# Layer 1 feed-forward: ternary products in float32r, each float32 value split into two parts

## What was changed

The weights get float32r copies, `up_whole` and `down_whole`. GpSimd makes them in this stage, three copies for each block (two of up and gate, one of down), those of block 0 ahead of the power, the others behind it. TensorE waits for a block's copies (`w_whole`).

Each float32 operand that isn't a weight is split in two float32r parts: a rounded one and the rest, v - rounded(v). For the normalised input ScalarE's copy out of `ps_x` now writes `x_high`, and VectorE makes `x_rest`. For `hidden` ScalarE makes `hid_high` and VectorE `hid_rest`, once a block. Every product is then done twice, with the rounded part and with the rest, into the same sum. `down` runs two blocks behind (LAG = 2), and waits once for each part.

```diff
+        HID, LAG = 3, 2
+        x_high, x_rest = (st.sb(s, [P, KD, T], F32R) for s in ("x_high", "x_rest"))
+        hid_high, hid_rest = (st.sb(s, [P, HID, T], F32R) for s in ("hid_high", "hid_rest"))
+        up_whole, down_whole = st.sb("up_whole", [P, KD, 2, HK, P], F32R), st.sb("down_whole", [P, HK, D], F32R)
...
             def _(pool):
+                def whole(b):
+                    for k in range(KD):
+                        nc.gpsimd.tensor_copy(up_whole[:, k, :, b, :], up_of(b)[:, k])
+                    nc.gpsimd.tensor_copy(down_whole[:, b, :], downT[:, b, :]).then_inc(w_whole, 1)
+
+                whole(0)
                 row_norm.power(nc, env, pool)
+                for b in range(1, HK):
+                    whole(b)
...
                 def down(b):
-                    pe.wait_ge(hidden_made, b + 1)
+                    pe.wait_ge(hid_rounded, b + 1)
                     for n in range(NT):
-                        ins = nc.tensor.matmul(ps_y[:, n, 0:D], hidden[:, b % DEPTH, n * P:(n + 1) * P], downT[:, b, :], start=(b == 0), stop=(b == HK - 1))
+                        nc.tensor.matmul(ps_y[:, n, 0:D], hid_high[:, b % HID, n * P:(n + 1) * P], down_whole[:, b, :], start=(b == 0), stop=False)
+                    pe.wait_ge(hid_split, b + 1)
+                    for n in range(NT):
+                        ins = nc.tensor.matmul(ps_y[:, n, 0:D], hid_rest[:, b % HID, n * P:(n + 1) * P], down_whole[:, b, :], start=False, stop=(b == HK - 1))
...
                         for k in range(KD):
-                            ins = nc.tensor.matmul(ps[:, b % DEPTH, 0:T], upT[:, k, first + b * P:first + (b + 1) * P], xT[:, k, :], start=(k == 0), stop=(k == KD - 1))
+                            nc.tensor.matmul(ps[:, b % DEPTH, 0:T], up_whole[:, k, j, b, :], x_high[:, k, :], start=(k == 0), stop=False)
+                        if b == 0 and j == 0:
+                            pe.wait_ge(x_split, 1)
+                        for k in range(KD):
+                            ins = nc.tensor.matmul(ps[:, b % DEPTH, 0:T], up_whole[:, k, j, b, :], x_rest[:, k, :], start=False, stop=(k == KD - 1))
                         ins.then_inc(done, 1)
-                    if b > 0:
-                        down(b - 1)
-                down(HK - 1)
+                    if b >= LAG:
+                        down(b - LAG)
+                for b in range(HK - LAG, HK):
+                    down(b)
...
+                def round_hidden(b):
+                    act.wait_ge(hidden_made, b + 1)
+                    if b >= HID:
+                        act.wait_ge(down_made, b - HID + 1)
+                    nc.scalar.copy(hid_high[:, b % HID, :], hidden[:, b % DEPTH, :]).then_inc(hid_rounded, 1)
+
+                silu(0)
+                for b in range(HK):
+                    if b + 1 < HK:
+                        silu(b + 1)
+                    round_hidden(b)
...
+                def split_hidden(b):
+                    dve.wait_ge(hid_rounded, b + 1)
+                    if b >= HID:
+                        dve.wait_ge(down_made, b - HID + 1)
+                    nc.vector.tensor_tensor(hid_rest[:, b % HID, :], hidden[:, b % DEPTH, :], hid_high[:, b % HID, :].bitcast(F32), ALU.subtract).then_inc(hid_split, 1)
+
+                gate(0)
+                for b in range(HK):
+                    if b + 1 < HK:
+                        gate(b + 1)
+                    split_hidden(b)
```

More of the change, by code:

```diff
@@ L19 @@
 F16 = mybir.dt.float16
+F32R = mybir.dt.float32r
 U16 = mybir.dt.uint16
@@ L1733, in l1_ffn @@
         ps_x = st.ps("ps_x", [P, NT, KD, P])
-        names = ("scale_made", "xh_made", "x_turned", "x_copied", "up_made", "gate_made", "silu_made", "hidden_made", "down_made", "added")
-        scale_made, xh_made, x_turned, x_copied, up_made, gate_made, silu_made, hidden_made, down_made, added = (st.sem(s) for s in names)
+        names = ("scale_made", "xh_made", "x_turned", "x_rounded", "x_split", "w_whole", "up_made", "gate_made", "silu_made", "hidden_made", "hid_rounded", "hid_split",
+                 "down_made", "added")
+        (scale_made, xh_made, x_turned, x_rounded, x_split, w_whole, up_made, gate_made, silu_made, hidden_made, hid_rounded, hid_split,
+         down_made, added) = (st.sem(s) for s in names)
+        up_of = lambda b: upT[:].rearrange("p k (j b h) -> p k j b h", j=2, h=P)[:, :, :, b, :]
         with st.block() as block:
@@ L1757, in _ @@
                 ins.then_inc(x_turned, 1)
-                pe.wait_ge(x_copied, 1)
+                pe.wait_ge(x_rounded, 1)
                 for b in range(HK):
-                    for first, ps, read, done in ((0, ps_up, silu_made, up_made), (H, ps_gate, hidden_made, gate_made)):
+                    pe.wait_ge(w_whole, b + 1)
+                    for j, ps, read, done in ((0, ps_up, silu_made, up_made), (1, ps_gate, hidden_made, gate_made)):
                         if b >= DEPTH:
@@ L1772, in _, with silu @@
                 act.wait_ge(x_turned, 1)
-                nc.scalar.copy(xT[:].rearrange("p k (n t) -> p n k t", t=P), ps_x[:]).then_inc(x_copied, 1)
-                for b in range(HK):
+                nc.scalar.copy(x_high[:].rearrange("p k (n t) -> p n k t", t=P), ps_x[:]).then_inc(x_rounded, 1)
+                def silu(b):
                     act.wait_ge(up_made, b + 1)
@@ L1785, in _, with gate @@
                 nc.vector.tensor_tensor(out_scale[:], gamma[:, 2:3], env.gates[:, 5:6], ALU.mult).then_inc(scale_made, 1)
-                for b in range(HK):
+                dve.wait_ge(x_turned, 1)
+                dve.wait_ge(x_rounded, 1)
+                nc.vector.tensor_tensor(x_rest[:].rearrange("p k (n t) -> p n k t", t=P), ps_x[:], x_high[:].bitcast(F32).rearrange("p k (n t) -> p n k t", t=P),
+                                        ALU.subtract).then_inc(x_split, 1)
+                def gate(b):
                     dve.wait_ge(silu_made, b + 1)
@@ L1789, in _ @@
                     if b >= DEPTH:
[L1791 removed]
+                        dve.wait_ge(hid_rounded, b - DEPTH + 1)
+                        dve.wait_ge(hid_split, b - DEPTH + 1)
                     nc.vector.scalar_tensor_tensor(out=hidden[:, b % DEPTH, :], in0=ps_gate[:, b % DEPTH, 0:T], scalar=gamma[:, 1:2], in1=act_up[:, b % DEPTH, :],
                                                    op0=ALU.mult, op1=ALU.mult).then_inc(hidden_made, 1)
+                def split_hidden(b):
[8 more added lines that the diff above has]
+                    split_hidden(b)
                 dve.wait_ge(scale_made, 1)
```

3 lines of the change are left out of this document (1 added, 2 removed).

## The computation

```python
def ternary_quant(w):
    scale = jnp.mean(jnp.abs(w)) + EPS
    q = jnp.clip(jnp.round(w / scale), -1.0, 1.0) * scale
    return w + jax.lax.stop_gradient(q - w)
wu = ternary_quant(W_up); wg = ternary_quant(W_gate); wd = ternary_quant(W_down)
up = jnp.einsum('bsd,ed->bse', x, wu)          # x: normalised, 256 features
gate = jnp.einsum('bsd,ed->bse', x, wg)        # 1024 hidden features
hidden = jax.nn.silu(up) * gate
return jnp.einsum('bse,de->bsd', hidden, wd)
# x = x + tanh(g_ffn[1]) * the above
```

## Where the time went without the edit

| | |
|---|---|
| time, median of 3 runs | 713.47 us (713.17 to 714.85) |
| span of the profiled execution, slowest core (core 3) | 710.8 us |
| spans of the 8 cores | 694.5 to 710.8 us |
| busy over the span: PE / DVE / ACT / POOL | 548.0 / 474.8 / 377.2 / 42.4 us |
| the stage `l1f`, core 3 | 424.1 to 454.5 us of the span |
| of it, the eight blocks on PE | 430.3 to 453.6 us |

### Its profile

How to read it: one execution, slowest core, us unless ns; L and a number is a source line. 1 busy time by engine, 2 the same in 40 slices (tenths; PEclk the granted TensorE clock), 3 DMA queues, 4 the chain that set the end, 5 groups by cost and what they waited for, 6 DMA issues and landing times. The chain is left out here.

```text
span 710.8 us, 9707 instructions; the slowest of 8 cores (694.5 to 710.8 us)
## 1 busy us (share of the span) xinstructions
PE 548.0 (77%) x3192; PEld 387.2 (54%) x3192; DVE 474.8 (67%) x1176; ACT 377.2 (53%) x838; POOL 42.4 (6%) x70
## 2 busy tenths in 40 slices
PE   1799999976698988999886558877788755386643
PEld 1688889863387776888665247631222222255521
DVE  4577777762288997998664831358888855646456
ACT  6587777751364388635561322258888862313211
POOL 1121221201000000000002000100000000000000
PEclk9999999988899999999999657985555556769976
DMA  8402222205944436433403008108989992000000
GB/s 260 141 1 90 90 90 97 83 0 155 292 141 107 145 92 195 144 90 107 137 11 90 0 2 255 46 0 142 178 156 159 167 149 68 0 0 1 1 1 15
DMA packets 103074, 69.23 MB, mean 97 GB/s; under 512 B 72976, under 2 KB 98672, under 8 KB 101872
## 3 DMA queue, kind: packets, MB, share of 16 engines
q1 hardware_dynamic: 103024, 68.62, 37.8%
HBM read 51.57 MB, written 0.26 MB: 73 GB/s over the span
## 5 line engine op out<-in xcount | busy, mean ns | idle before, releaser
L2002 ACT ACTIVATE l2x_r<-l2x_ps_s,l2x_shift,l2x_q_scale 128x512 int16<-128x512 f32 (+1 forms) x96 | 87.2, 915 | 15.8 <-DVE l2x_shift L2033 14.6
L2017 DVE TENSOR_REDUCE l2x_top<-l2x_ps_s 128x1 f32<-128x512 f32 (+1 forms) x96 | 79.7, 863 | 14.1 <-PE l2x_ps_s L1969 13.6
L1969 PE MATMUL l2x_ps_s<-KT,l2x_QT 64*128 64x512 bf16 x128 | 67.5, 606 | 23.3 <-ACT l2x_r L2002 21.1
L1127 PE MATMUL l0f_ps_y<-l0f_down,l0f_hid 128*128 128x256 f32 (+1 forms) x188 | 51.7, 398 | 10.4 <-DVE l0f_hid L1160 10.0
L317 PE MATMUL l0x_ps<-l0x_w_buf,l0x_xs 128*128 128x256 f32 (+1 forms) x256 | 51.0, 343 | 8.0 <-ACT l0x_xs L446 6.5
L1115 PE MATMUL l0f_ps_g<-HT,l0f_up 128*128 128x256 f32 (+1 forms) x188 | 50.3, 391 | 6.5 <-PEq L998 6.5
L1115 PE MATMUL l0f_ps_u<-HT,l0f_up 128*128 128x256 f32 (+1 forms) x188 | 49.8, 389 | 0.0
L317 PEld LDWEIGHTS l0x_ps<-l0x_w_buf,l0x_xs 128*128 128x128 f32 x256 | 41.4, 200 | 13.9 <-issue 5.7
L1157 DVE TENSOR_TENSOR l0f_half<-l0f_half,l0f_ps_u 128x256 f32<-128x256 f32 (+1 forms) x47 | 19.7, 420 | 35.6 <-ACT l0f_half L1145 17.0
L1115 PEld LDWEIGHTS l0f_ps_g<-HT,l0f_up 128*128 128x128 f32 (+1 forms) x188 | 36.8, 197 | 12.2 <-issue 6.9
L1127 PEld LDWEIGHTS l0f_ps_y<-l0f_down,l0f_hid 128*128 128x128 f32 (+1 forms) x188 | 33.0, 193 | 18.7 <-DVE l0f_hid L1160 13.3
(11 more groups left out here) (465 smaller groups left out, 1131.6 us busy)
## 6 DMA issues: line engine op xcount, KB each, us to landing
l0f_up<-in_l0f_up SPq DMA_DIRECT2D x23, 512.0 KB, 4.9
l0x_w_buf<-in_l_w SPq DMA_DIRECT2D x8, 1024.0 KB, 6.6
l0f_down<-in_l0f_down SPq DMA_DIRECT2D x23, 256.0 KB, 6.5
l0x_p_buf<-in_l_p SPq DMA_DIRECT2D x8, 512.0 KB, 8.1
l3x_wo<-in_l3x_o SPq DMA_DIRECT2D x1, 2048.0 KB, 12.9
CT<-in_ctxT SPq DMA_DIRECT2D x1, 1792.0 KB, 19.8
l1f_up<-in_l1f_upT SPq DMA_DIRECT2D x1, 1024.0 KB, 11.2
l1f_up<-in_l1f_gateT SPq DMA_DIRECT2D x1, 1024.0 KB, 13.5
```

The costliest lines, as they stand in the source:

```text
L1127: ins = nc.tensor.matmul(ps_y[:, n, :], hid[0:r, s, n * P:(n + 1) * P], down[0:r, i % RING, j, :], start=(b == 0 and n == 0), stop=(b == N ...
L1969: ins = nc.tensor.matmul(bank_of(bank, width)[:, c:c + L2_BANK], QT[rows, h // PAIR, n * P:(n + 1) * P], KT[rows, h // PAIR, first + c:fir ...
L2002: nc.scalar.activation(r[:, m % TURNS_OUT, first:first + width], bank_of(bank, width), ACT.Exp, scale=q_scale[:, n, h:h + 1], bias=shift[: ...
L2017: nc.vector.tensor_reduce(top[:, m % DEPTH, k:k + 1], bank_of(bank, width), AX.X, ALU.max).then_inc(topped, 1)
```

## On the chip

The kernel now needs 0.77% less time.

| | before | after |
|---|---|---|
| time, median (lowest run) | 713.74 us (709.89) | 708.17 us (704.08) |
| ratio, 95% interval | | 0.9923, 0.9894 to 0.9953 |
| stage start to the sum into X, median of 8 cores | 29.5 us | 22.3 us |
| normalised input of the next stage to its first score product | 18.2 us on every core (two: 18.4) | 18.2 to 21.7 us |

The change saves 5.5 us (3.4 to 7.6). 705.6 had been forecast, 7.85 us less, with a range from 703.5 to 712.0. One of the changed kernel's 12 runs (744.71 us) had a lower clock on four of the cores and is not in the ratio; without such runs its median is 707.84 us, and the medians of the later experiments leave them out. The stage gave 7.2 us at the median of the cores; the next stage took some back, most on cores 2 and 3. The profiled execution took 705.95 us, spans 690.8 to 704.2 us; the rows are core 3's, the core of the rows of before.

The account below looks back on a forecast made before the run. PE was taken as the bound, from 430.26 us on. Stream -9.65, casts +1.1, L177 +0.5, splits +0.1 and end +0.1 sum to -7.85 us: 713.5 becomes 705.6 us, range 703.5 to 712.0 (about 80%).

Parts of the forecast that it names:

- Price of a product: PE stream: a float32r product of 256 columns takes one pass, 0.108 us at full clock, 0.213 at the low one.
- A: Rival on the PE stream: float32r no quicker than float32, 0.43 us a product, 736 us; 5%.
- B: Rival on the PE stream: two passes a product, 0.216 us, giving 715.2 us, no change; 8%.
- Clock rise: PE stream: full clock comes 4.65 us behind the first product, worth +-0.8 us.
- C: Rival on the PE stream: PE stays at 1.2 GHz through the stage, 713.0 us; 6%.
- Casts ahead of the power: Stage's start on GpSimd: three casts of 0.37 us delay everything by 1.1 us, ends 0.9 and 1.8.
- L178 beside casts: Head, VectorE's pair (L177 before the change) slowed by GpSimd's casts of block 1: +0.5 us, ends 0 and 1.1.
- Wait for `x_rest`: Behind the first two products: PE stalls 0.35 us for VectorE's rest of the normalised input.
- Tail: Last gate product to the sum into X: 2.35 us instead of 2.25, +0.1 us.
- Hiding of `down`'s second half: Each block: the split's 1.37 us hides behind 15 products, 1.62 us, with 0.25 us to spare.
- GpSimd (D): Rival: GpSimd binds through casts of 0.7 us or more or splits holding it up; 708 to 713 us, 7%.
- Next stage at 0 us: Next stage's start: four more semaphore clears and this stage's transfers stay covered, costing nothing, end 0.3 us.

Follow-up runs that it names:

- narrow products: Changed kernel with each up and gate product of 256 columns cut into two of 128; first product to X 34.4 to 34.6 us on all cores.
- the early issue: Changed kernel with the next stage's four transfers issued in this stage; query products begin 0.14 us behind their input on every core, stage 21.7 us.
- the filled end: Changed kernel plus four unused float32 products behind the last `down`; clock fell on no core, 0.84 us cost on every core, stage 22.3 us.
- second profile: Changed kernel run again as it is, beside the others on one chip; 707.38 us, ratio to before 0.9925 (0.9899 to 0.9952).

## Afterwards

### Why the prediction held, and where it didn't

The time fell into the range and near the forecast: 2.2 us above it in the first runs, 1.8 in the second. By its own steps, core 3:

- **Price of a product: mis-sized.** One record and one pass a product was right, but it takes 0.120 us and not 0.108. On 64 products that is 0.8 us more. The narrow products point to the weight load, whose 0.11 us I had let hide exactly; what adds the last 0.012 us is open. A and B are out: one record a product, 0.24 us a pair. The Trainium skill ("FP8 and Floating Point Precision", TensorE Precision Notes) has a true FP32 product take four passes. By that, one pass is an estimated 0.108 us, a quarter of 0.43, and the trace is 0.012 over it.
- **Clock rise: mis-sized.** 3.3 us behind the first product on core 3 instead of 4.65, but 5.3 to 5.4 on five of the eight cores, inside the 3 to 6 that had been named. Both together: first product to last gate product 11.87 us on core 3, where the steps gave 11.55, and 12.6 on those five. C is out.
- **Casts ahead of the power:** 1.05 us for 1.1. Right.
- **L178 beside casts: mis-sized.** 0.13 us instead of 0.5. A GpSimd operation of 0.4 us costs VectorE far less than the copies of 0.62 or the memset of 1.81 on which the term was built.
- **Wait for `x_rest`:** 0.30 for 0.35. Tail: 2.42 for 2.35. Right.
- **Hiding of `down`'s second half: right.** No wait in the blocks; only the end has one. The spare time needs the two blocks of delay: with one, 5.6 us are lost.
- **GpSimd (D):** it doesn't bind, since the clock is low for the first blocks; its casts end at 431.9, when `hid_rest` begins (split 0.53 instead of 0.42 once). The room was thinner than argued: begun only behind the normalised input, the same casts cost 1.2 us. And the price falls on the other engine: the prediction let a split delay GpSimd's casts, the runs show casts that delay the split.
- **Next stage at 0 us: this step failed.** The prediction looked at the transfers issued in this stage ("over before 442 ... still covered, with 4 us to spare"). It didn't look at those that the next stage issues itself, nor at the clock that stage begins with. Measured: up to 2.4 us for transfers (the early issue removed it) and 5.8 us on each core on which the clock falls at the stage's start: none in the first profile (core 3 lost 1.6 us later, behind its wait for transfers), 3 of 8 in the second, against none of 16 in the two profiles with float32 products. As a mean over the cores the next stage took back 0.9 us in the first profile and 2.2 in the second. That the fall comes with this product type or with the shorter, gappier end is not separated; the filled end was no answer.

Core 3's stage is 8.0 us shorter (29.6 to 21.6; -7.85 forecast), so the terms' errors nearly cancelled there, by luck: its clock rose early. The stage of the median core is 7.2 us shorter. So of the 2.35 us that the saving of 5.5 lacks to the forecast, about 0.65 lie in the stage, in product price and clock rise, and most of the rest in this last step.

### What to carry to other kernels

Where TensorE is the bound and one factor is exactly representable, two float32r products in place of one float32 product cost 0.24 us instead of 0.43 at 256 columns, and should be kept that wide: halves of 128 columns cost as much each as the whole. Price the copies by the engine that is idle and by what they lock out: the same casts cost 1.2 us with three of the 24 ahead of the power, 1.2 us with all of them behind the normalised input, and about 0.1 us once an idle ScalarE took half. When a stage gets shorter, look at what the next one issues for itself and at which clock it starts, on every core.

### What the runs showed of the hardware

- A float32r product of 256 columns takes 0.120 us at full clock and 0.213 at the low one, ratio 1.78 and not 2; at 128 columns 0.213 at the low clock as well.
- TensorE shown busy at 6.00 of 6.00 us with narrow float32r products stayed at 1.2 GHz for 31 us, on all eight cores. With the products of 256 columns the clock rose 3.3 to 5.4 us behind the first (up to 6.6 in the second profile).
- Float32 products that are no part of the computation lifted the clock ahead of the real ones. On a core where PE was busy for 2.11 of 4.00 us behind them it was lost again.
- A VectorE operation with both inputs in SBUF was held for as long as GpSimd had the next cast ready: 2.15 us instead of 0.42. One with an input in `ps_gate` was not.
- SyncE's one issue of `w_dq` took 9.54 us on core 3 of the changed kernel (6.2 to 11.8 over the runs), so that SyncE can set a short stage's end, as on core 5 with the transfers early.
